# Rotary cross attention: context projections first and partly inside the power attention, pieces squared and rotated out of PSUM, turned tiles copied by ScalarE

**Profiler page.** One profiled execution on the slowest core, in us unless ns is written; L12 is line 12 of the kernel. 1 busy time (PEld: TensorE's weight loads), 2 busy tenths in 40 slices (PEclk: granted clock), 3 DMA queues, 4 the chain that ended last, 5 costly groups with the idle time before them and its releaser, 6 DMA issues. The chain is left out here.

```text
span 660.4 us, 10586 instructions; the slowest of 8 cores (639.8 to 660.4 us)
## 1 busy us (share of the span) xinstructions
PE 570.6 (86%) x3708; PEld 470.3 (71%) x3708; DVE 395.6 (60%) x1049; ACT 330.3 (50%) x729; POOL 264.5 (40%) x238
## 2 busy tenths in 40 slices
PE   4999976987897899979899997989678866778997
PEld 4999954554896799944478887954346545658997
DVE  2677767996555466767736214238897353365554
ACT  5877626985663655433455544211235323136663
POOL 2555522010683444126846425204242212017884
PEclk8999978999799899998688886778889977888999
DMA  8960029000913700060000009230000069020000
GB/s 242 332 230 1 2 67 323 11 1 1 323 69 128 262 1 1 2 224 0 2 1 0 1 1 316 106 109 0 1 0 1 1 226 354 20 87 1 2 1 17
DMA packets 4068, 57.33 MB, mean 87 GB/s; under 512 B 560, under 2 KB 816, under 8 KB 1840
## 3 DMA queue, kind: packets, MB, share of 16 engines
q1 hardware_dynamic: 4016, 56.66, 25.6%
HBM read 56.40 MB, written 0.26 MB: 86 GB/s over the span
## 5 line engine op out<-in xcount | busy, mean ns | idle before, releaser
L1043 POOL TENSOR_TENSOR exact_parts<-arena,exact_parts 128x768 fp32r<-128x768 f32 (+1 forms) x43 | 76.3, 1779 | 28.3 <-PE bank L1103 13.3
L219 POOL TENSOR_TENSOR arena<-arena 128x1 f32<-128x1 f32 x24 | 12.8, 551 | 104.7 <-DVE arena L201 104.7
L1062 PE MATMUL bank<-exact_parts 128*128 128x256 f32 x164 | 45.4, 297 | 2.0 <-ACT exact_parts L1135 2.0
L1063 PE MATMUL bank<-exact_parts 128*128 128x256 f32 x164 | 44.6, 292 | 0.0
L1135 ACT ACTIVATE exact_parts<-arena 128x768 fp32r<-128x768 f32 (+1 forms) x43 | 35.2, 819 | 10.2 <-DVE x_tokens L848 5.7
L178 PE MATMUL bank<-const_sb 128*128 128x128 f32 x176 | 29.1, 334 | 12.7 <-PEq L2769 5.3
L178 PEld LDWEIGHTS bank<-const_sb 128*128 128x128 f32 x176 | 26.8, 240 | 16.4 <-DMA const_sb<-in_const 4.2
L1068 PE MATMUL bank<-exact_parts 128*128 128x256 f32 x164 | 34.8, 298 | 1.0 <-POOL exact_parts L1043 0.8
L1062 PEld LDWEIGHTS bank<-exact_parts 128*128 128x128 f32 x164 | 33.2, 202 | 2.4 <-ACT exact_parts L1135 2.4
L1063 PEld LDWEIGHTS bank<-exact_parts 128*128 128x128 f32 x164 | 33.2, 203 | 0.0
L1147 ACT ACTIVATE exact_parts<-bank 128x256 fp32r<-128x256 f32 x43 | 16.5, 384 | 31.5 <-DVE bank L1196 30.0
(11 more groups left out here) (380 smaller groups left out, 1867.9 us busy)
## 6 DMA issues: line engine op xcount, KB each, us to landing
arena<-in_w_L3f SPq DMA_DIRECT2D x1, 9616.0 KB, 33.2
arena<-in_w_L0a SPq DMA_DIRECT2D x7, 1280.0 KB, 22.7
arena<-in_w_L2a SPq DMA_DIRECT2D x1, 6800.0 KB, 23.3
arena<-in_w_L1a SPq DMA_DIRECT2D x1, 6280.0 KB, 23.5
arena<-in_w_L1x SPq DMA_DIRECT2D x1, 6272.0 KB, 22.4
arena<-in_w_L0f SPq DMA_DIRECT2D x1, 6088.0 KB, 23.5
arena<-in_w_L1f SPq DMA_DIRECT2D x1, 3608.0 KB, 13.6
arena<-in_w_L3sel SPq DMA_DIRECT2D x1, 1408.0 KB, 6.8
```

What stands on the lines that cost most here:

```text
L1043: nc.gpsimd.tensor_tensor(exact(wl[:, i % LOW_SLOTS, :]), chunk_w[:, c, :], wh[:, i % SLOTS, :], ALU.subtract).then_inc(wl_done, 1)
L1062: nc.tensor.matmul(banks[n], high[:, n * KD + k, :], xh[:, k, :], start=(k == 0), stop=False)
L1063: nc.tensor.matmul(banks[n], high[:, n * KD + k, :], xl[:, k, :], start=False, stop=False)
```

**Starting point.**

| what | us |
|---|---|
| time of the kernel, median of 3 runs | 662.64 (662.38 to 663.93) |
| span of the profiled execution on its slowest core (core 5) | 660.4 |
| span of the fastest core in it (core 2) | 639.8 |
| TensorE busy with matmuls, share of the span | 570.6 (86%) |
| VectorE, ScalarE, GpSimd busy | 395.6, 330.3, 264.5 |
| rotary cross attention in this trace, from the last addition to x of the power attention to its own last one | 284.9 to 395.5 |

**Computes.**

```python
x = x + _L1_attn_ref(_layernorm(x), ...)            # power attention, 16 heads of 128
x = x + _L1_xattn_ref(_layernorm(x), ctx_2048, ...)  # the sublayer rearranged here

def _L1_xattn_ref(x, h_ctx_kv, wq, wk, wv, wo, wk_ctx, wv_ctx, q_norm_w, k_norm_w):
    q = (x @ wq).reshape(B, L, 16, 128)              # L = 128 tokens, 256 features
    k = (x @ wk).reshape(B, L, 4, 128)
    v = (x @ wv).reshape(B, L, 4, 128)
    q, k = rms_norm(q, q_norm_w), rms_norm(k, k_norm_w)
    k_ctx = rms_norm((h_ctx_kv @ wk_ctx).reshape(B, T, 4, 128), k_norm_w)
    v_ctx = (h_ctx_kv @ wv_ctx).reshape(B, T, 4, 128)
    q = q * cos + rotate_half(q) * sin
    k = k * cos + rotate_half(k) * sin
    k_full, v_full = concat([k_ctx, k]), concat([v_ctx, v])     # then repeated for 16 heads
    probs = softmax(q @ k_full^T / sqrt(128) + causal_mask)
    return (probs @ v_full).reshape(B, L, 2048) @ wo
```

**Modification.** The pieces come in another order: the context k and v of both sequences are pieces 0 to 3, then k, q0, v, q1, q2, q3 of sequence 0 and the same of sequence 1. Pieces 0 to 2 are projected by TensorE within the last steps of the power attention and behind its loop, into banks of their own; piece 3 comes behind the turning of the normalised x. The context is turned at the start of the power attention, and the filler products at the start of the rotary sublayer go. The copy of a piece to SBUF goes too: ScalarE squares it and VectorE multiplies it straight out of its PSUM bank, so the bank is free when VectorE has made its products. The squares have two buffers where they had one. The copy of turned tiles moves from VectorE to ScalarE. Units start in step 9, in a loop that starts at step 3.

```diff
-def normalise(core, s, tokens=None, before_low=None):
+def normalise(core, s, tokens=None, before_low=None, warm=True):
...
-        keep_clock(core)
+        if warm:
+            keep_clock(core)
...
+        context_features(core, pe, None, ctx_turned, ctxT_done, core.bank[7:8])
         n_tensor(pe)
+        pe.wait_ge(ctxT_done, B // 2)
...
+            if step == HQ:
+                pe.wait_ge(core.weights_loaded["L1x"], 16)
+                pe.wait_ge(v_done, 4)
+                core.context_pieces["matmul"](0, 0)
+            if step == HQ + 1:
+                core.context_pieces["matmul"](0, 1)
+            if step == HQ + 2:
+                core.context_pieces["matmul"](1, 0)
+        core.context_pieces["matmul"](1, 1)
+        for k in range(KD):
+            core.context_pieces["matmul"](2, k)
...
+        context_features(core, None, act, ctx_turned, ctxT_done, core.bank[7:8])
         n_scalar(act)
...
-    KINDS = ["k", "kc", "q0", "v", "vc", "q1", "q2", "q3"]
-    NP, NU = 2 * len(KINDS), 16
-    ROPES = [n for n in range(NP) if KINDS[n % 8][0] != "v"]
-    VALUES = [n for n in range(NP) if KINDS[n % 8][0] == "v"]
-    NR, NV = len(ROPES), len(VALUES)
-    LEAD, LAG_T, LAG_O, LAG_Y, LAG_X = 8, 2, 3, 4, 3
+    PIECES = [(0, "kc"), (0, "vc"), (1, "kc"), (1, "vc"), (0, "k"), (0, "q0"), (0, "v"), (0, "q1"), (0, "q2"), (0, "q3"),
+              (1, "k"), (1, "q0"), (1, "v"), (1, "q1"), (1, "q2"), (1, "q3")]
+    NP, NU = len(PIECES), 16
+
+    ROPES = [0, 4, 5, 2, 7, 8, 9, 10, 11, 13, 14, 15]
+    ROPED_AT = [3, 4, 5, 6, 7, 8, 9, 10, 11, 13, 14, 15]
+    TURNED_AT = [6, 7, 8, 9, 10, 11, 12, 13, 14, 16, 17, 18]
+    VALUES = [n for n in range(NP) if PIECES[n][1][0] == "v"]
+    FIRST, LEAD, LAG_T, LAG_O, LAG_Y = 3, 9, 2, 3, 4
     STEPS = LEAD + NU + LAG_Y
-    ready = {}
-    for r, n in enumerate(ROPES):
-        ready[(n // 8, KINDS[n % 8])] = r + 1
+    ready = {PIECES[n]: r + 1 for r, n in enumerate(ROPES)}
...
-    raw, cos_part, sin_part, turned_in = carve(2, 512), carve(2, 512), carve(2, 512), carve(2, 512)
-    square = carve(512)
+    cos_part, sin_part, turned_in = carve(2, 512), carve(2, 512), carve(2, 512)
+    square = carve(2, 512)
...
+    piece_bank = lambda n: core.bank[{0: 7, 1: 0, 2: 5, 3: 2}[n] if n < 4 else n % 2]
...
+    n_vector, n_gpsimd, n_tensor, n_scalar = normalise(core, s, warm=False)
...
+    def project(n, k):
+
+        i, kind = PIECES[n]
+        src = ccur if kind[-1] == "c" else xcur
+        rhs = proj["q"][:, :, 512 * int(kind[1]):512 * int(kind[1]) + 512] if kind[0] == "q" else proj[kind]
+        last = nc.tensor.matmul(piece_bank(n)[:, :], src[:, k, i * P:(i + 1) * P], rhs[:, k, :],
+                                start=(k == 0), stop=(k == KD - 1))
+        if k == KD - 1:
+            last.then_inc(piece_made, 1)
+
+    core.context_pieces["matmul"] = project
...
-        context_features(core, pe, None, ctx_turned, ctxT_done, core.bank[2:4])
+        pe.wait_ge(v_done, 1)
         n_tensor(pe)
-        pe.wait_ge(s["features_done"], B)
-        pe.wait_ge(ctxT_done, B // 2)
-        pe.wait_ge(core.weights_loaded["L1x"], 16)
-        for step in range(STEPS):
+        for step in range(FIRST, STEPS):
             if step < NP:
-                n, i, kind = step, step // 8, KINDS[step % 8]
-                src = ccur if kind[-1] == "c" else xcur
-                rhs = proj["q"][:, :, 512 * int(kind[1]):512 * int(kind[1]) + 512] if kind[0] == "q" else proj[kind]
-                if n >= 2:
-                    pe.wait_ge(raw_done, sum(m < n - 1 for m in ROPES))
-                    if any(m < n - 1 for m in VALUES):
-                        pe.wait_ge(v_done, sum(m < n - 1 for m in VALUES))
+                n = step
+                if n == 4:
+                    pe.wait_ge(s["features_done"], B)
+                if n >= 6:
+
+                    if n - 2 in VALUES:
+                        pe.wait_ge(v_done, VALUES.index(n - 2) + 1)
+                    else:
+                        pe.wait_ge(parts_done, ROPES.index(n - 2) + 1)
                 for k in range(KD):
-                    last = nc.tensor.matmul(p_bank[n % 2][:, :], src[:, k, i * P:(i + 1) * P], rhs[:, k, :],
-                                            start=(k == 0), stop=(k == KD - 1))
-                last.then_inc(piece_made, 1)
-            if step - LAG_X in ROPES:
-                r = ROPES.index(step - LAG_X)
+                    project(n, k)
...
+            if step in TURNED_AT:
+                r = TURNED_AT.index(step)
                 pe.wait_ge(roped, r + 1)
-                if r:
+                if r == 0:
+                    pe.wait_ge(v_done, 2)
+                else:
                     pe.wait_ge(rope_done, r)
                 for h in range(4):
...
-        context_features(core, None, act, ctx_turned, ctxT_done, core.bank[2:4])
+        def square_piece(r):
+            act.wait_ge(piece_made, ROPES[r] + 1)
+            if r >= 2:
+                act.wait_ge(reduced, r - 1)
+            nc.scalar.activation(square[:, r % 2, :], piece_bank(ROPES[r])[:, :], ACT.Square).then_inc(square_done, 1)
+
+        def keep_values(n):
+            i, kind = PIECES[n]
+            act.wait_ge(piece_made, n + 1)
+            nc.scalar.copy(v[:, i, 0 if kind == "vc" else 1, :], piece_bank(n)[:, :]).then_inc(v_done, 1)
+
+        keep_values(1)
+        square_piece(0)
         n_scalar(act)
-        for step in range(LEAD + NU + LAG_O):
-            if step in ROPES:
-                n, r = step, ROPES.index(step)
-                act.wait_ge(piece_made, n + 1)
-                if r >= 2:
-                    act.wait_ge(parts_done, r - 1)
-                nc.scalar.copy(raw[:, r % 2, :], p_bank[n % 2][:, :]).then_inc(raw_done, 1)
-                act.wait_ge(raw_done, r + 1)
-                if r:
-                    act.wait_ge(reduced, r)
-                nc.scalar.activation(square, raw[:, r % 2, :], ACT.Square).then_inc(square_done, 1)
+        for step in range(FIRST, LEAD + NU + LAG_O):
+            if step > FIRST and step in ROPED_AT:
+                square_piece(ROPED_AT.index(step))
+            if step in TURNED_AT:
+                r = TURNED_AT.index(step)
+                i, kind = PIECES[ROPES[r]]
+                act.wait_ge(rope_turned, r + 1)
+                if kind[0] == "q":
+                    out = qT[:, i, 4 * int(kind[1]):4 * int(kind[1]) + 4, :]
+                else:
+                    own = 0 if kind == "kc" else P
+                    out = kT[:, i, :, own:own + P]
+                nc.scalar.copy(out, heads(x_bank[:, :])).then_inc(rope_done, 1)
...
+        def rope_parts(r):
+            i, kind = PIECES[ROPES[r]]
+            src = heads(piece_bank(ROPES[r])[:, :])
+            dve.wait_ge(square_done, r + 1)
+            if r >= 2:
+                dve.wait_ge(roped, r - 1)
+            part = heads(cos_part[:, r % 2, :])
+            if kind == "kc":
+                last = nc.vector.tensor_tensor(part, src, over(w["kn"]), ALU.mult)
+            else:
+                cw, sw = tables[kind[0]]
+                nc.vector.tensor_tensor(part, src, over(cw), ALU.mult)
+                part = heads(sin_part[:, r % 2, :])
+                nc.vector.tensor_tensor(part[:, :, 0:64], src[:, :, 64:128], over(sw[:, 0:64]), ALU.mult)
+                last = nc.vector.tensor_tensor(part[:, :, 64:128], src[:, :, 0:64], over(sw[:, 64:128]), ALU.mult)
+            last.then_inc(parts_done, 1)
+
+        def rope_factor(r):
+            i, kind = PIECES[ROPES[r]]
+            col = first_column(kind)
+            into = sums[:, i, col:col + 4]
+            nc.vector.tensor_reduce(into, heads(square[:, r % 2, :]), AX, ALU.add).then_inc(reduced, 1)
+            dve.wait_ge(reduced, r + 1)
+            if kind[0] == "k":
+                nc.vector.tensor_scalar(into, into, 1.0 / HD, EPS, ALU.mult, ALU.add).then_inc(sums_done, 1)
+            else:
+                nc.vector.tensor_scalar(into, into, HD * EPS, None, ALU.add).then_inc(sums_done, 1)
...
+        rope_parts(0)
+        rope_factor(0)
...
-        for step in range(LEAD + NU):
-            if step - LAG_X in ROPES:
-                n = step - LAG_X
-                r, i, kind = ROPES.index(n), n // 8, KINDS[n % 8]
-                dve.wait_ge(rope_turned, r + 1)
-                if kind[0] == "q":
-                    out = qT[:, i, 4 * int(kind[1]):4 * int(kind[1]) + 4, :]
-                else:
-                    own = 0 if kind == "kc" else P
-                    out = kT[:, i, :, own:own + P]
-                nc.vector.tensor_copy(out, heads(x_bank[:, :])).then_inc(rope_done, 1)
+        for step in range(FIRST + 1, LEAD + NU):
...
-            if step in ROPES:
-                r, i, kind = ROPES.index(step), step // 8, KINDS[step % 8]
-                col = {"k": 0, "kc": 4}.get(kind, 8 + 4 * int(kind[1]) if kind[0] == "q" else 0)
-                into = sums[:, i, col:col + 4]
```

(96 more changed lines are left out.)

**After the run.** Run time went down by 3.1%.

The changed kernel takes 642.46 us (median of 4 runs, 640.52 to 645.01) and the kernel before 663.28 us beside it (662.38 to 667.56): the ratio is 0.9691, with a 95% interval of 0.9613 to 0.977. That is 20.8 us, where 7.8 were forecast and the range ended at 650.0. Medians are of all executions of a kernel, ratios and their intervals only of those in which no die of the chip was slowed as a whole.

What follows compares the result with a forecast made beforehand. The prediction took TensorE to bound the rotary sublayer; 6.8 us for moved work plus 2.5 for middle waits minus 1.5 for held banks gave 7.8 us, so 654.8 us, between 650.0 and 660.0.

Steps and rivals of the forecast that it cites:

- What bounds the sublayer: Rotary steady part: TensorE busy 18.00 of 18.00 us, so work taken from VectorE or ScalarE gives nothing by itself.
- Work moved ahead: Four context pieces, 8.6 us, leave TensorE's rotary path for idle or waiting time; 6.8 us gain net of costs.
- Waits in the middle and held banks: Mid-rotary GpSimd wait and low clock: 2.5 us gain, half of some 5; banks held at start: 1.5 us loss.
- The clock: Rotary steady part: granted clock taken as 0.81 for pricing products, with no term for a change of it.
- The strongest way to the other side: TensorE stalls at start and sequence 1, then low clock: some 10 us, for 665; chance of slower 0.05.

**Why the prediction was wrong.**

The main cause of the 20.8 us is the early start, that is three context projections done inside and right behind the power attention. With it undone and the filler products back the kernel took 661.7 us beside 665.5 of the kernel before, so 17.0 of the 20.8 us were gone; the filler products alone, put back into the changed kernel, cost 0.8 us of the sublayer and left its clock at 1.00. The early start gives two things of different kinds. One is TensorE's work moved into idle time: 5.9 us in the rotary sublayer, measured at full clock as 93.3 against 87.4 us. The other is the clock: filled idle time ahead of the sublayer keeps all cores at a granted clock of 1.00 in it, where the two slowest cores of the kernel before ran it at about 0.8. That was shown apart from the change: the kernel before, less its filler products, with six unused products in the same idle time, took 656.1 us beside 667.7 (ratio 0.9831, 0.968 to 0.9982), and its rotary sublayer 99.3 to 100.0 us on every core. Without the six products, on other chips, two cores of the kernel before took 109.7 and 110.9 us for it, and six cores 111.3 to 113.0 when only its filler products were left out.

Step by step:

- **What bounds the sublayer: right for the steady part, too wide for the rest.** The forecast read TensorE as the limit and said that work taken from VectorE or ScalarE in the steady part gives nothing by itself; it put nothing for the waits on VectorE in the kernel before. From 310 to 320 us on core 2 of the kernel before, TensorE was busy for only 5.18 us and VectorE, the third figure, for 9.83; then the clock fell:

```profile
310.00:320.00 10.00, 5.18 (x20) 2.96 (x20) 9.83 (x27) 4.75 (x12) 7.67 (x8) 1.00 0.01 2
320.00:330.00 10.00, 9.97 (x45) 6.87 (x46) 5.56 (x13) 5.05 (x13) 9.60 (x10) 0.83 0.00 2
```

  On core 1 of the kernel before TensorE waited five times before the steady part (the time in brackets, with what it waited for). Three of these, 2.90 us, are for VectorE's copies of turned tiles, line 1818:

```profile
296.05 0.66 PE L1698 MATMUL bank<-const_sb,arena 128*128 128x128 f32 x4 [1.61 <-POOL arena L1661]
...
299.12 0.63 PE L1698 MATMUL bank<-const_sb,arena 128*128 128x128 f32 x4 [0.70 <-DVE arena L1818]
...
311.68 0.63 PE L1698 MATMUL bank<-const_sb,arena 128*128 128x128 f32 x4 [1.27 <-DVE arena L1818]
...
316.11 0.63 PE L1698 MATMUL bank<-const_sb,arena 128*128 128x128 f32 x4 [0.93 <-DVE arena L1818]
...
321.06 1.12 PE L1718 MATMUL bank<-const_sb,arena 128*128 128x128 f32 x4 [3.17 <-POOL arena L1669]
321.97 3.05 PE L1689 MATMUL bank<-arena,xn_features 128*128 128x512 f32 x4
```

  With the turned tiles put back on VectorE the changed kernel's rotary sublayer took 89.7 us instead of 87.4.
- **Work moved ahead: right, and nearly of the right size, in part by luck.** The forecast gave 6.8 us net to four context pieces, priced at the clock of 0.81; measured are 5.9 us in the rotary sublayer for three of them at full clock, less about 0.4 by which the power attention got longer on the cores that had 76.8 us. The fourth was not measured by itself and is in the next term.
- **Waits in the middle and held banks: right in sign, too small.** The forecast gave 2.5 us to the order of the pieces, half of "some 5 us" that its rows put at 4.5 (3.0 of wait and 1.5 of low clock), and took 1.5 us for banks held until VectorE is done, 1.0 us in all. Everything but the early start gives 99.8 - 93.3 = 6.5 us at full clock. The order alone gave 1.5 us (98.3 against 99.8), and the copy on ScalarE 2.3 us when it alone was undone. Another 0.5 us comes with the filler products gone and the idle time filled, as the kernel before with these two takes 99.3 us at full clock. The other 2.2 us belong to the parts together, the fourth piece among them, and were not split. The rows show where the time was: the five waits of core 1 above are 7.7 us in sum and the four products behind the last of them took 3.05 us instead of 1.88; in the changed kernel TensorE waits there 4.1 us in all, 0.43 and 0.80 us of it for banks and 1.23, 1.43 and 0.24 us for GpSimd.
- **The clock: missed, and the largest term.** This is the step that failed. The forecast took 0.81 from the slowest core as the clock of the steady part and put no term for a change of it. It was the clock of two of eight cores. At full clock the kernel before needs 99.8 to 102.4 us for this sublayer and its slowest core took 110.9, so the clock was worth 8.5 to 11.1 us there. The sum on the slowest cores is 5.9 + 6.5 + 11.1 = 23.5 us, which is 110.9 - 87.4. Experts behind it got 3.0 us shorter (41.4 to 38.4). About 7 us of this came back later in the span, where core 7 after reads 0.81 from 470 to 500 us: its sink attention took 94.3 us against 93.0 on core 5 before, the last three sublayers before the final one 29.5, 14.6 and 10.5 us against 26.9, 12.1 and 10.1, and the final one 69.7 against 69.1.
- **The strongest way to the other side** was, for the forecast, stalls at the start and at sequence 1, each followed by products at the low clock. Such stalls exist in the changed kernel (1.23 and 1.43 us for GpSimd at 311.9 and 317.0 us), but none was followed by a clock below 1.00.

The granted clock of 0.81 is neither full speed nor the 1.2 GHz level. The Trainium skill, "TensorE: Matmul & The Clock Gate", Part 1 on the clock gate, describes a peak-current limiter that takes a whole die to 13/16 of 2.4 GHz once three of its cores run dense matmuls, and advises to budget 1.95 GHz for sustained dense matmuls on all cores. The figure agrees with 0.81 here. The rest agrees in part only: on die 1 of the kernel before, cores 4 and 5 were at 0.8 and cores 6 and 7 at 0.98 and 0.96, and all eight cores of the changed kernel held 1.00 through a sublayer in which TensorE was busy for 81.3 of 87.4 us. The measurement decides: priced at 1.95 GHz throughout, this sublayer would hide the largest term of what the change gave.

Over all profiled executions, one of each kernel, the count is this. Five kernels had nothing in the idle time ahead of the sublayer, with TensorE busy for 3.7 to 7.1 of the 8 us from 276 to 284 us; 2, 8, 8, 4 and 6 of their eight cores were at about 0.8 in it, 28 of 40. Six kernels had products there, with 7.4 to 8.0 us busy, and none of their cores was, 0 of 48; 16 of these 48 ran on a chip where the kernel before itself took only 652.0 us, so they say little. The cores of one execution may fall together, so this is five executions against the four on other chips. Why a fuller approach keeps the clock is open. No run changed the depth of the idle time by steps, or separated it from the times at which the eight cores come to the sublayer, and the kernel before was not profiled on the chip of the 656.1 us.

**What to carry to other kernels.**

Look at the granted clock of every core by stage before taking a rate from the slowest one: a core at 0.81 while others do the same work at 1.00 is a gain of 8 to 11 us that no engine's row shows. Where a stage of dense matmuls follows a stretch in which TensorE is partly idle (busy for 5.3 to 7.0 of 8 us in the kernel before), put its first independent work into that stretch; here that paid about three times its own duration, 17.0 us for 5.9. Test the clock apart from the work, with unused products in the same place, and on more than one chip, since one in four here showed the kernel before at 652 us instead of 665 to 668.

**What was not expected of the hardware.**

- Useless work made a kernel faster: six float32 products of 128x512 in idle time ahead of the rotary sublayer took the kernel before, less its filler products, to 656.1 us beside 667.7 (ratio 0.9831, 0.968 to 0.9982).
- The cores that fell to 0.81 in this sublayer were whole pairs each time. In the kernel before they were 4 and 5; without its filler products, 0 and 1 and 4 to 7, with 2 and 3 at 0.98 to 1.00; with the new order alone, 0 to 3.
- The 0.81 goes somewhere else when it is kept out of one stage. In the kernel before with the six unused products all eight cores passed the rotary sublayer at 0.98 to 1.00, then read 0.80 or 0.81 from 425 to 515 us, and took 93.3 to 94.3 us for the sink attention, where the full-clock cores of the kernel before took 90.2 to 91.2.
- Chips differ by more than many changes give: the kernel before had medians of 665.5, 665.8, 652.0 and 667.7 us on four of them.
